# A one-core DLRM tower: thirteen tables picked by matmul instead of fourteen, one more gathered, and layer 1 of tile 2 placed ahead of tile 3's dot products

## The chip, the cores and the metric

The kernel runs on one core of one Trainium2 chip. The metric is the device time of one execution in microseconds (us). Before the change it is 122.72 us, the median of 3 runs (122.5 to 123.34).

## The reference, cut to what matters

For 512 samples the reference looks up one row of 128 floats in each of 26 tables, puts the sample's dense vector in front, takes all 351 dot products of pairs among these 27 vectors, and runs a three-layer network on dense vector, dot products and dense vector again.

```python
e = jnp.stack([tbl_0[ids[:, 0]], ..., tbl_25[ids[:, 25]]], axis=1)        # 512 x 26 x 128
combined = jnp.concatenate([dense[:, None, :], e], axis=1)                 # 512 x 27 x 128
dots = jnp.einsum('bnd,bmd->bnm', combined, combined)[:, TRIU_I, TRIU_J]   # 351 pairs
h = jnp.concatenate([dense, dots, dense], axis=1)
h = jnp.maximum(h @ W_top1 + b_top1, 0.0)                                  # 607 -> 512
h = jnp.maximum(h @ W_top2 + b_top2, 0.0)                                  # 512 -> 256
y = h @ W_top3                                                             # 256 -> 1
```

Twelve of the tables have 1000 rows, seven have 1250, six have 12500 and one has 125000.

## The kernel before

**Two ways to look up.** Rows come to the core either by an indirect DMA from GpSimd ("gathered": 12 tables, 4 tiles of 128 samples, so 48 gathers of 128 rows), or by matmul ("picked": 14 tables, the twelve of 1000 rows and two of 1250). A picked table is loaded whole. Its rows are cut into chunks of 128; for each chunk a selector (`onehot`, 128 rows by 512 samples, 1.0 where the sample's id is the row) is multiplied with the chunk. So that nothing of float32 is lost, the table is split into a high part (`table_hi`, a copy by ScalarE, L378) and a low part (`table_lo`, a subtraction by VectorE, L522), and each chunk takes two matmuls, high (L610) and low (L620). Two tables go side by side as two lanes, so a chunk is four matmuls of 512 columns.

**Passes.** The work is a list of passes of two lanes. A table of 1250 rows doesn't fit eight chunks; the pair of long tables has a pass 0 of two chunks (rows 1024 on) and a pass 1 of eight, both with the same ids and the same sums. Passes 2 to 7 are the twelve short tables, eight chunks each. In a full pass VectorE makes seven selectors for both lanes (L509, by comparison of `ids_row` with a row number), and ScalarE makes the eighth as an absolute distance (L397) and a Relu (L405). There is one set of eight selector buffers: a selector of the next pass waits until the low matmuls have read its buffer (`chunk_done`). `ORDER` says in which order a pass goes through its chunks; before it is 2 to 7, then 0 and 1. TensorE does the whole high half of a pass, then (at some passes) transposes, then the low half, which waits for the split (`lo_ready`). `LO_AFTER` says which tables VectorE splits after which pass's selectors. ScalarE moves the finished sums to `cols`, the array of all 27 vectors by sample, and does the splits into the high part one pass ahead.

**SyncE's queue** holds, in order: ids row 0 (512 KB, both lanes), the tables of passes 0 and 1, ids row 1, the tables of pass 2, the dense features, the weights of layer 2; then each pass's tables once a buffer is free (`lo_ready`), each ids row once its buffer is, and last the weights of layer 1, in the buffers of the tables.

**Gathers.** GpSimd issues gather k = 12 t + n in order of tile t and table n. The first 20 are free; from then on every fifth waits for the high half of a pass (`hi_used`), from number 41 they wait for dots: gather 41 until tile 1's dots are done, gather 45 until tile 2's (`PAUSES`). From 41 on each has a memset of a scratch tile in front (`breath`). TensorE in turn waits in front of tile 0's dots until the gathers up to 40 have landed, and in front of tile 2's until those up to 44 have (`LANDED`, L652). Gathered rows lie samples by features; TensorE transposes them in groups of up to four tables (`turn`, L648) and ScalarE or VectorE moves a group to `cols` (L347, L378).

**Dots and layers.** For each tile, 128 small matmuls (L682) in two halves give the dot products in the PSUM tensor `dots_ps` (four banks, two of which serve as sums in every other pass). ScalarE and VectorE move them into `z`, each by two sweeps of eight copies (`evacuate`, `under`, `over`, L355); tile 0's are moved in two parts, the other tiles' once both halves are done. Then come layer 1 with its dense part (L700) and its main part (L709, 32 matmuls in four blocks), layer 2 (L723, sums in spare columns of `acc_ps`, for tiles 2 and 3 in `turn_ps`) and layer 3 (L733). The order on TensorE is written out by hand at the end of the program: rest of the turns of tile 1, dots 0, dense part 0, turns of tile 2, dots 1, turn; layer 1 and 2 of tile 0; dots 2 with layer 3 of tile 0 and two turns of tile 3 between its halves; dense part, layer 1 and 2 of tile 1; two turns; dots 3 with layer 3 of tile 1 between; dense part, layer 1 and 2 of tile 2; and the same of tile 3. While the columns of tile 3 are moved to `z`, TensorE has all of tile 2's layer 1 to do. ScalarE and VectorE have lists of their own in the same spirit.

## Time and profile before

| | before |
|---|---|
| median of 3 runs | 122.72 us (122.5 to 123.34) |
| profiled execution: time / span | 122.84 us / 121.0 us |
| TensorE busy (matmuls) | 106.1 us, 88% |
| VectorE busy | 85.4 us, 71% |
| ScalarE busy | 78.1 us, 65% |
| GpSimd busy | 56.2 us, 46% |
| DMA moved | 16.97 MB |

The profile is of one execution. Its span runs from the first to the last event that it records; the time around it is a little longer. PE is TensorE, PEld its weight loads, DVE VectorE, ACT ScalarE, POOL GpSimd, SP SyncE. Busy shares are averages over stages that differ: the passes fill about the first 66 us, the rest is dots and layers. Starts of matmuls are recorded and their ends modelled, so a row's duration overlaps the next row's start.

### The profile page before, as it was taken

Reading aid. Unit: us, or ns where it says so; the run is one execution under the profiler, and the core shown is the slowest. Engines: PE = TensorE matmul, PEld = TensorE weight load, DVE = VectorE, ACT = ScalarE, POOL = GpSimd, SP = SyncE. Lnnn points to the kernel's source line nnn. Section 1 sums busy time; section 2 is a strip of 40 time slices with the busy share of each in tenths; the row PEclk is TensorE's granted clock in tenths of the full one; section 3 lists DMA queues with packets and bytes.
Section 4 is the critical chain, followed back from the end, with each engine's and each line's share of the span. In section 5 each row is a group of like instructions: output and inputs, shape, how many; then the busy total and the mean of one; then the engine's idle time right before and its main releaser. Section 6 shows DMA issues by size and latency. Waiting matters only on the chain. (4 is left out here: it accounts for less than half of the span.)

```text
span 121.0 us, 2635 instructions
## 1 busy us (share of the span) xinstructions
PE 106.1 (88%) x1036; PEld 92.2 (76%) x1036; DVE 85.4 (71%) x170; ACT 78.1 (65%) x146; POOL 56.2 (46%) x64
## 2 busy tenths in 40 slices
PE   0059999799999999999999997599599979999991
PEld 0045887588888888888888996598589968999990
DVE  5769969999999998998651799787126680476002
ACT  4177367999999899793953599569325490448020
POOL 3477777877778777787760000068103800000000
PEclk9999999999999999999999999999999999999999
DMA  3899999787677887951110000001000100000000
GB/s 112 263 402 392 386 390 385 279 267 279 181 269 238 311 291 234 361 221 47 45 43 22 0 5 0 5 20 47 22 5 5 43 22 5 0 0 8 0 0 1
DMA packets 5582, 16.97 MB, mean 140 GB/s; under 512 B 1473, under 2 KB 1729, under 8 KB 5442
## 3 DMA queue, kind: packets, MB, share of 16 engines
q1 hardware_dynamic: 3890, 13.64, 30.6%
q0 software_dynamic: 1536, 3.15, 9.5%
q8 instruction: 8, 0.13, 0.5%
q10 hardware_dynamic: 144, 0.02, 0.1%
q14 instruction: 4, 0.03, 0.1%
HBM read 16.80 MB, written 0.00 MB: 139 GB/s over the span
## 5 line engine op out<-in xcount | busy, mean ns | idle before, releaser
L337 POOL DMA_INDIRECT rows<-tbl,ids_sb x48 | 53.0, 1103 | 16.8 <-issue 12.1
L509 DVE TENSOR_SCALAR onehot<-ids_row,row_number 128x1024 fp32r<-128x1024 int32 x49 | 33.6, 754 | 2.4 <-PE acc_ps L620 1.8
L355 DVE COPY z<-dots_ps 30x128 f32<-30x128 f32 (+5 forms) x80 | 21.0, 263 | 5.9 <-PE dots_ps L682 3.8
L378 ACT ACTIVATE z<-dots_ps 30x128 f32<-30x128 f32 (+5 forms) x80 | 19.7, 246 | 8.3 <-PE dots_ps L682 7.2
L610 PE MATMUL acc_ps<-onehot,table_hi 128*128 128x512 f32 x68 | 17.7, 413 | 7.5 <-ACT table_hi L378 7.5
L610 PEld LDWEIGHTS acc_ps<-onehot,table_hi 128*128 128x128 f32 x68 | 13.4, 201 | 10.9 <-issue 7.2
L378 ACT ACTIVATE table_hi<-table_raw 128x1024 fp32r<-128x1024 f32 (+1 forms) x16 | 15.1, 981 | 8.5 <-DMA table_raw<-picked_tables 8.5
L682 PE MATMUL dots_ps<-cols 128*64 128x52 f32 x512 | 16.4, 222 | 4.0 <-DVE z L355 2.0
L682 PEld LDWEIGHTS dots_ps<-cols 128*64 128x64 f32 x512 | 15.6, 138 | 5.3 <-issue 2.4
L522 DVE TENSOR_TENSOR table_lo<-table_raw,table_hi 128x1024 fp32r<-128x1024 f32 (+1 forms) x16 | 17.1, 1114 | 1.0 <-ACT table_hi L378 1.0
L620 PE MATMUL acc_ps<-onehot,table_lo 128*128 128x512 f32 x68 | 17.3, 407 | 0.0
L378 ACT ACTIVATE cols<-turn_ps 128x512 f32<-128x512 f32 (+1 forms) x10 | 10.8, 1077 | 9.1 <-PE turn_ps L648 9.0
L620 PEld LDWEIGHTS acc_ps<-onehot,table_lo 128*128 128x128 f32 x68 | 13.2, 196 | 2.8
L709 PE MATMUL acc_ps<-z,table_raw 128*128 128x128 f32 x128 | 15.1, 276 | 0.0
L709 PEld LDWEIGHTS acc_ps<-z,table_raw 128*128 128x128 f32 x128 | 14.6, 192 | 0.2 <-issue 0.2
L335 POOL MEMSET breath<- 128x256 f32 x7 | 2.3, 323 | 23.2 <-PE dots_ps L682 15.8
L610 PE MATMUL dots_ps<-onehot,table_hi 128*128 128x512 f32 x48 | 11.7, 392 | 0.7 <-ACT onehot L405 0.7
L620 PE MATMUL dots_ps<-onehot,table_lo 128*128 128x512 f32 x48 | 11.6, 394 | 0.0
L610 PEld LDWEIGHTS dots_ps<-onehot,table_hi 128*128 128x128 f32 x48 | 8.9, 188 | 3.0 <-ACT onehot L405 1.2
L620 PEld LDWEIGHTS dots_ps<-onehot,table_lo 128*128 128x128 f32 x48 | 8.9, 188 | 1.8
L378 ACT ACTIVATE cols<-acc_ps 128x512 f32<-128x512 f32 (+2 forms) x10 | 9.5, 1080 | 0.7 <-PE acc_ps L620 0.7
L405 ACT ACTIVATE onehot<-distance 128x1024 fp32r<-128x1024 f32 x7 | 7.4, 1062 | 3.3 <-PE dots_ps L620 2.2
(43 smaller groups left out, 76.2 us busy)
## 6 DMA issues: line engine op xcount, KB each, us to landing
table_raw<-picked_tables SPq DMA_DIRECT2D x14, 512.0 KB, 7.5
ids_row<-ids_picked SPq DMA_DIRECT2D x7, 512.0 KB, 5.1
table_raw<-w SPq DMA_DIRECT2D x1, 1536.0 KB, 7.7
rows<-tbl,ids_sb POOLq DMA_INDIRECT x48, 4.4
w_sb<-w SPq DMA_DIRECT2D x1, 512.0 KB, 10.9
table_raw<-picked_tables SPq DMA_DIRECT2D x2, 128.0 KB, 4.5
dense_sb<-dense SPq DMA_DIRECT2D x1, 256.0 KB, 10.0
ids_sb<-ids ACTq DMA_DIRECT2D x1, 24.0 KB, 3.3
```

The source lines that it names most:

```text
L335: nc.gpsimd.memset(breath[:], 0.0).then_inc(breathed, 1)
L337: nc.gpsimd.indirect_dma_start(rows[:, t % GATHER_RING, n, :], None, tables[GATHERED[n]][:, :], index).then_inc(rows_in[t][g], 16)
L355: last = copy(z[QUAD * q:QUAD * q + rows_of, t % 2, :, QUAD * s + b0:QUAD * s + b1], src.rearrange("i b c -> i c b"))
L378: return nc.scalar.activation(dst, src, ACT.Copy)
L405: nc.scalar.activation(onehot[:, ACT_CHUNK], distance[:], ACT.Relu, bias=1.0, scale=-1.0).then_inc(onehot_ready["scalar"], 1)
L509: nc.vector.tensor_scalar(onehot[:, c], ids_row[:, pair % IDS_RING], row_number[first_row][:, c:c + 1], None, ALU.is_equal).then_inc(oneho ...
L522: last = nc.vector.tensor_tensor(table_lo[:, p % 2, i, part], table_raw[:, slot + i, part], table_hi[:, p % 2, i, part], ALU.subtract)
L610: last = nc.tensor.matmul(sums[i], table_hi[:, p % 2, i, c, :], onehot[:, c, i, :], start=first and c == ORDER[p][0], stop=False)
L620: return nc.tensor.matmul(sums[i], table_lo[:, p % 2, i, c, :], onehot[:, c, i, :], start=False, stop=last_one and c == ORDER[p][-1])
L682: last = nc.tensor.matmul(dots_ps[2 * QUAD * g:2 * QUAD * (g + 1), b, :, 0:NODES - 1], two.rearrange("d b n -> d (b n)"), two[:, :, 1:NODE ...
L709: last = nc.tensor.matmul(h1_ps(o), w1_sb[:, c, o * P:(o + 1) * P], z[:, t % 2, c, :], start=False, stop=(c == CHUNKS - 1), skip_group_che ...
```

## The change

Thirteen tables are picked: the twelve short ones and one of 1250 rows. The long one goes alone in pass 0, its rows cut in two halves of 640 (five chunks each), one to a lane, both lanes adding into the same sum; passes 1 to 6 are the twelve short tables. There are 53 chunks where there were 58. Pass 0 reads one lane of ids (256 KB) and two half tables of 320 KB. Its selectors are for one lane: VectorE makes five, splits lane 0, makes three and splits lane 1; ScalarE makes the last two (`make_long`). TensorE goes through lane 0, high and low, then lane 1 (`pick_long`). SyncE's queue is then: ids row 0, both halves, first table of pass 1, ids row 1, second table of pass 1, dense, tables of pass 2, ids row 2, the weights of layer 2, and on as before. `ORDER` becomes 5, 6, 0 to 4, 7.

There are 13 gathered tables and 52 gathers, in groups of 4, 4, 4 and 1 for every tile. The memset in front of late gathers is gone. Gather 38 now waits until tile 0's dots are done, 41 until tile 1's, 45 until tile 2's; in front of tile 0's, 1's and 2's dots TensorE waits until the gathers up to 37, 40 and 44 have landed. Every fifth gather from number 20 still waits for the high half of pass 3, 4, and so on, of which the last is now pass 6. The clearing of the spare slots of `cols` moves from VectorE to GpSimd, in front of its wait for the ids. Turns: dense after pass 1's high half, then (0,0), (0,1), (0,2) with (0,3), and (1,0) with (1,1) in passes 3 to 6; all of tile 0's groups are moved by ScalarE.

On TensorE layer 1 of tile 2 (with its dense part) goes in front of tile 3's dots, with the last two turns of tile 3 between its blocks. So that this can be, layer 2 and 3 of tile 1 have their sums in the upper two banks of `dots_ps`, layer 2 of tile 1 waits until tile 2's columns are moved, and tile 3's dots wait until those sums are read. The lists of ScalarE and VectorE follow.

```diff
+NP = (NUM_PICKED + 1) // 2
+BY_ROWS = sorted(range(NUM_TABLES), key=lambda f: TABLE_ROWS[f])[:NUM_PICKED]
+LONG = BY_ROWS[-1]
+PICKED = [LONG] + BY_ROWS[:-1]
+assert max(TABLE_ROWS[f] for f in BY_ROWS[:-1]) <= P * FULL_CHUNKS and TABLE_ROWS[LONG] <= 2 * LONG_ROWS
+CHUNKS_OF = [LONG_CHUNKS] + [FULL_CHUNKS] * (NP - 1)
 CHUNKS_BEFORE = [sum(CHUNKS_OF[:p]) for p in range(NP + 1)]
-DVE_BEFORE = [sum(DVE_CHUNKS[:p]) for p in range(NP + 1)]
-ACT_BEFORE = [sum(ACT_CHUNKS[:p]) for p in range(NP + 1)]
...
+GROUPS = [range(s, min(s + 4, len(GATHERED))) for s in range(0, len(GATHERED), 4)]
+NG = len(GROUPS)
 GATHER_RING = 3
 
-PICK_TURNS = {NP - 3: [(0, 0)], NP - 2: [(0, 1)], NP - 1: [(0, 2), (1, 0)]}
-DENSE_PASS = 2
+PICK_TURNS = {NP - 4: [(0, 0)], NP - 3: [(0, 1)], NP - 2: [(0, 2), (0, 3)], NP - 1: [(1, 0), (1, 1)]}
+DENSE_PASS = 1
...
-LATE_GATHER = 41
-BREATH = 256
-
-
-PAUSES = {41: 1, 45: 2}
-LANDED = {0: 41, 2: 45}
-
-LO_AFTER = [[0], [1], [2, 3]] + [[p + 1] for p in range(3, NP - 1)] + [[]]
+
+PAUSES = {38: 0, 41: 1, 45: 2}
+LANDED = {0: 38, 1: 41, 2: 45}
+
+LO_AFTER = [[], [1], [2, 3]] + [[p + 1] for p in range(3, NP - 1)] + [[]]
...
-ORDER = [[0, 1] if n == LONG_CHUNKS else [2, 3, 4, 5, 6, 7, 0, 1] for n in CHUNKS_OF]
+ORDER = [list(range(LONG_CHUNKS))] + [[5, 6, 0, 1, 2, 3, 4, 7]] * (NP - 1)
...
+        spare = [dots_ps[:, 8 * i:8 * (i + 1)].rearrange("p b e c -> p (b e c)") for i in range(4)]
+
+        def picked_ps(p):
+
+            sums = [acc_ps[0][:], acc_ps[1][:]] if (NP - 1 - p) % 2 == 0 else spare[0:2]
+            return [sums[0], sums[0]] if p == 0 else sums
...
                 return turn_ps[o][:, 0, :]
+            if t == TILES - 3:
+                return spare[2 + o][:, 0:P]
             return acc_ps[0][:, 3 * P:4 * P] if o == 0 else acc_ps[1][:, P:2 * P]
...
             load_ids_row(0)
-            load_tables(0)
-            load_tables(1)
+            load_table(0, 0)
+            load_table(0, 1)
+            load_table(1, 0)
             load_ids_row(1)
-            load_tables(2)
+            load_table(1, 1)
             sp.dma_start(dense_sb[:], dense).then_inc(dense_in, 16)
-            sp.dma_start(w2_sb[:], w2).then_inc(w2_in, 16)
-            sp.dma_start(last_sb[:], last_weights).then_inc(small_in, 16)
-            for pair in range(IDS_RING, PAIRS):
-                p = FIRST_PASS[pair]
+            load_table(2, 0)
+            load_table(2, 1)
+            for p in range(IDS_RING, NP):
                 if p >= PASS_RING:
                     sp.wait_ge(lo_ready, p - PASS_RING + 1)
-                    load_tables(p)
-                last = LAST_PASS[pair - IDS_RING]
-                sp.wait_ge(onehot_ready["vector"], DVE_BEFORE[last + 1])
-                sp.wait_ge(onehot_ready["scalar"], ACT_BEFORE[last + 1])
-                load_ids_row(pair)
+                    load_table(p, 0)
+                    load_table(p, 1)
+                sp.wait_ge(onehot_ready["vector"], DVE_BEFORE[p - IDS_RING + 1])
+                sp.wait_ge(onehot_ready["scalar"], p - IDS_RING + 1)
+                load_ids_row(p)
+                if p == IDS_RING:
+                    sp.dma_start(w2_sb[:], w2).then_inc(w2_in, 16)
+                    sp.dma_start(last_sb[:], last_weights).then_inc(small_in, 16)
...
+            def make_long():
+
+                act.wait_ge(ids_row_in[0], 16)
+                act.wait_ge(numbers_ready, 5)
+                for j, c in enumerate(ACT_LONG):
+                    nc.scalar.activation(distance[:, j], ids_row[:, 0, 0], ACT.Abs,
+                                         bias=minus_row_long[:, c:c + 1]).then_inc(distance_ready, 1)
+                act.wait_ge(distance_ready, len(ACT_LONG))
+                nc.scalar.activation(onehot[:, ACT_LONG[0]:ACT_LONG[-1] + 1, 1], distance[:], ACT.Relu, bias=1.0,
+                                     scale=-1.0).then_inc(onehot_ready["scalar"], 1)
...
-            for t in range(TILES):
-                if t + 1 < TILES:
-                    evacuate(t + 1, 0, 0)
-                activate1(t)
-                if t + 1 < TILES:
-                    evacuate(t + 1, 0, 2)
-                activate2(t)
-                if t == 0:
-                    move_group(3, 0)
-                if t == 1:
-                    move_group(3, 2)
+            evacuate(1, 0, 0)
+            activate1(0)
+            evacuate(1, 0, 2)
+            activate2(0)
+            move_group(3, 0)
+            evacuate(2, 0, 0)
+            activate1(1)
+            evacuate(2, 0, 2)
+            activate2(1)
+            move_group(3, 2)
+            activate1(2)
+            evacuate(3, 0, 0)
+            activate2(2)
+            evacuate(3, 0, 2)
+            activate1(3)
+            activate2(3)
...
+            dve.wait_ge(numbers_ready, 5)
+            dve.wait_ge(ids_row_in[0], 16)
+            make_long(0, range(LONG_CHUNKS))
+            split_long(0).then_inc(long_lo_ready, 1)
+            make_long(1, [c for c in range(LONG_CHUNKS) if c not in ACT_LONG])
+            split_long(1).then_inc(lo_ready, 1)
+            for p in range(1, NP):
...
-            for t in range(TILES):
-                if t >= 1:
-                    move_y(t - 1)
-                if t == 1:
-                    move_group(3, 1)
-                if t + 1 < TILES:
-                    under(t + 1, 0, 1)
-                    over(t + 1, 0, 1)
-                    under(t + 1, 0, 3)
-                activate1(t)
-                if t + 1 < TILES:
-                    over(t + 1, 0, 3)
-                activate2(t)
-                if t == 1:
-                    move_group(3, 3)
-            move_y(TILES - 1)
+
+            def first_three(t):
+                under(t, 0, 1)
+                over(t, 0, 1)
+                under(t, 0, 3)
+
+            first_three(1)
+            move_group(2, 3)
+            activate1(0)
+            over(1, 0, 3)
+            activate2(0)
+            move_y(0)
+            first_three(2)
+            activate1(1)
+            over(2, 0, 3)
+            move_group(3, 1)
+            activate2(1)
+            move_y(1)
+            move_group(3, 3)
+            activate1(2)
+            first_three(3)
+            activate2(2)
+            over(3, 0, 3)
+            move_y(2)
+            activate1(3)
+            activate2(3)
+            move_y(3)
...
+            def pick_long():
+
+                for i in range(2):
+                    pe.wait_ge(hi_ready, i + 1)
+                    for c in range(LONG_CHUNKS):
+                        if i == 1 and c in ACT_LONG:
+                            pe.wait_ge(onehot_ready["scalar"], 1)
+                        else:
+                            pe.wait_ge(onehot_ready["vector"], i * LONG_CHUNKS + c + 1)
+                        last = high(0, i, c, start=(i == 0 and c == 0), stop=False)
+                    if i == 0:
+                        pe.wait_ge(long_lo_ready, 1)
+                        for c in range(LONG_CHUNKS):
+                            low(0, i, c, stop=False)
+                    else:
+                        last.then_inc(hi_used, 1)
+                        pe.wait_ge(lo_ready, 1)
+                        for c in range(LONG_CHUNKS):
+                            low(0, i, c, stop=(c == LONG_CHUNKS - 1)).then_inc(chunk_done, 1)
...
+                if t == TILES - 1:
+                    for engine in ("scalar", "vector"):
+                        pe.wait_ge(h2_ready[engine], TILES - 2)
+                    pe.wait_ge(y_moved, TILES - 2)
...
+                if t == TILES - 3:
+                    for engine in ("scalar", "vector"):
+                        pe.wait_ge(z_ready[engine], 2 * pieces_before(t + 2))
...
-            for t in range(TILES):
-                if t >= 1:
-                    layer1_dense(t)
-                if t + 1 == TILES:
-                    layer3(t - 1)
-                layer1(t, range(H1_ACT))
-                layer1(t, (H1_ACT,))
-                layer2(t)
-                if t == 0:
-                    def between():
-                        layer3(0)
-                        turn(3, 0)
-                        turn(3, 1)
-                    dots(2, between)
-                if t == 1:
-                    turn(3, 2)
-                    turn(3, 3)
-                    dots(3, lambda: layer3(1))
-            layer3(TILES - 1)
+            turn(2, 3)
+            layer1(0, range(H1_ACT))
+            layer1(0, (H1_ACT,))
+            layer2(0)
+
+            def between():
+                layer3(0)
+                turn(3, 0)
+
+            dots(2, between)
+            layer1_dense(1)
+            layer1(1, range(H1_ACT))
+            layer1(1, (H1_ACT,))
+            turn(3, 1)
+            layer2(1)
+            layer1_dense(2)
+            layer3(1)
+            layer1(2, range(2), ends=False)
+            turn(3, 2)
+            layer1(2, range(2, H1_ACT))
+            turn(3, 3)
+            layer1(2, (H1_ACT,))
+            dots(3)
+            layer2(2)
+            layer1_dense(3)
+            layer3(2)
+            layer1(3, range(H1_ACT))
+            layer1(3, (H1_ACT,))
+            layer2(3)
+            layer3(3)
```

## Rows read from the trace of the kernel before

**Rows 1.** The page's head

```profile
span 121.0 us, 2635 instructions
```

**Rows 2.** The chain of waits in order of time (start us, us, what)

```profile
84.11 2.44 DMA rows<-tbl,ids_sb
...
104.53 1.09 PE acc_ps L700 x8
105.62 3.57 PE acc_ps L709 x32
...
112.42 3.77 PE acc_ps L709 x32
```

**Rows 3.** Table by stretch (length; TensorE's busy time; granted clock; DMA share; GB/s)

```profile
5.00:10.00 5.00, 2.73 (x7) 1.00 1.01 386
```

**Rows 4.** Timeline of TensorE, 0 to 60 us (start, us, what, idle before it)

```profile
7.27 2.05 PE L610 MATMUL acc_ps<-onehot,table_hi 128*128 128x512 f32 x4 [7.27 <-ACT table_hi L378]
9.12 1.91 PE L620 MATMUL acc_ps<-onehot,table_lo 128*128 128x512 f32 x4
11.25 4.27 PE L610 MATMUL acc_ps<-onehot,table_hi 128*128 128x512 f32 x16 [0.23 <-ACT table_hi L378]
15.36 3.79 PE L620 MATMUL acc_ps<-onehot,table_lo 128*128 128x512 f32 x16
...
27.77 3.79 PE L610 MATMUL acc_ps<-onehot,table_hi 128*128 128x512 f32 x16
31.40 3.79 PE L620 MATMUL acc_ps<-onehot,table_lo 128*128 128x512 f32 x16
```

**Rows 5.** Timeline of ScalarE, 4 to 27 us

```profile
5.36 0.42 ACT L378 ACTIVATE table_hi<-table_raw 128x256 fp32r<-128x256 f32 x1 [2.87 <-DMA table_raw<-picked_tables]
6.75 0.42 ACT L378 ACTIVATE table_hi<-table_raw 128x256 fp32r<-128x256 f32 x1 [0.98 <-DMA table_raw<-picked_tables]
...
13.17 1.06 ACT L378 ACTIVATE table_hi<-table_raw 128x1024 fp32r<-128x1024 f32 x1 [1.97 <-DMA table_raw<-picked_tables]
```

**Rows 6.** Timeline of VectorE, 4 to 27 us

```profile
7.88 4.72 DVE L509 TENSOR_SCALAR onehot<-ids_row,row_number 128x1024 fp32r<-128x1024 int32 x7
12.52 2.35 DVE L522 TENSOR_TENSOR table_lo<-table_raw,table_hi 128x1024 fp32r<-128x1024 f32 x2
16.08 4.80 DVE L509 TENSOR_SCALAR onehot<-ids_row,row_number 128x1024 fp32r<-128x1024 int32 x7 [1.21 <-PE acc_ps L620]
```

**Rows 7.** Timeline of TensorE, 58 to 121 us

```profile
61.37 1.03 PE L648 MATMUL turn_ps<-identity,rows 128*128 128x128 f32 x8
...
66.89 3.94 PE L682 MATMUL dots_ps<-cols 128*64 128x52 f32 x128
...
76.90 2.08 PE L682 MATMUL dots_ps<-cols 128*64 128x52 f32 x64 [1.78 <-DVE z L355]
...
86.64 2.08 PE L682 MATMUL dots_ps<-cols 128*64 128x52 f32 x64 [1.23 <-DMA rows<-tbl,ids_sb]
...
99.92 2.08 PE L682 MATMUL dots_ps<-cols 128*64 128x52 f32 x64 [0.76 <-DVE cols L347]
```

**Rows 8.** Timeline of GpSimd, the last gathers before the pause

```profile
59.34 1.02 POOL L337 DMA_INDIRECT rows<-tbl,ids_sb  x1 [0.30 <-issue]
...
62.31 0.94 POOL L337 DMA_INDIRECT rows<-tbl,ids_sb  x1 [0.70 <-PE turn_ps L648]
```

**Rows 9.** The gathers' line, durations in ns (shortest, median, longest)

```profile
L337 POOL DMA_INDIRECT rows<-tbl,ids_sb x48: 940/1020/1970, 4.4 to 96.0; - x48
```

**Rows 10.** Timeline of VectorE, 56 to 121 us

```profile
104.58 3.64 DVE L355 COPY z<-dots_ps 30x128 f32<-30x128 f32 x12 [1.74 <-PE dots_ps L682]
...
109.55 1.22 DVE L355 COPY z<-dots_ps 8x128 f32<-8x128 f32 x4
```

**Rows 11.** Timeline of ScalarE, 56 to 121 us

```profile
108.34 0.49 ACT L466 ACTIVATE h<-acc_ps 128x384 f32<-128x384 f32 x1 [1.54 <-PE acc_ps L709]
108.85 2.25 ACT L378 ACTIVATE z<-dots_ps 30x128 f32<-30x128 f32 x8
```

More of the change, by code:

```diff
@@ L154, in moved_count @@
 def moved_count(engine, tile, group):
-    return sum(mover(t, g) == engine for t, g in GROUP_AT if (t, g) <= (tile, group))
+    return sum(mover(t, g) == engine for t in range(tile + 1) for g in range(NG)
+               if (t, g) <= (tile, group))
 def pieces_of(t):
@@ L596, in pick @@
             def pick(p):
[L598 to L599 removed]
                 pe.wait_ge(hi_ready, 2 * p + 2)
[L601 to L604 removed]
+                if p >= 2:
+                    pe.wait_ge(picked_moved, 2 * p - 3)
+                for k, c in enumerate(ORDER[p]):
@@ L605, in pick @@
                     if c == ACT_CHUNK:
[L606 removed]
+                        pe.wait_ge(onehot_ready["scalar"], p + 1)
                     else:
[L608 removed]
+                        pe.wait_ge(onehot_ready["vector"], DVE_BEFORE[p] + k + 1)
                     for i in range(2):
[L610 to L611 removed]
+                        last = high(p, i, c, start=(k == 0), stop=False)
```

241 lines of the change are left out of this document (112 added, 129 removed).

## The prediction

> **What bounds the kernel now.** I read the page first, for the span of 121.0 us [rows 1] and for the list of busy times, in which TensorE stands first. The chain of waits, followed back from the end, says which part is strictly serial: it reaches back to a gather at 84.11 and from there is almost all TensorE, with layer 1, layer 2 and the dots in one line [rows 2]. The timelines by engine tell the rest. From pass 2 on, TensorE runs its passes end to end, a half of sixteen matmuls in 3.63 us (27.77 to 31.40), a full pass in 7.25 us [rows 4]. VectorE spends nearly the same on a pass: seven selectors in 4.84 us or a little less (4.80 here) and a split of two tables in 2.35 us, 7.2 us in all [rows 6]. So two engines are full while the passes run, and a pass that goes takes 7.25 us with it only if neither comes late to the next one. After the passes TensorE has small waits at the dots: 1.78, 1.23 and 0.76 us [rows 7].
>
> **Front, what goes.** Before, passes 0 to 7 hold 58 chunks, after, passes 0 to 6 hold 53. A chunk is four matmuls, so 20 matmuls of 0.227 us go, 4.5 us of TensorE: one full pass less (7.25 us), and pass 0 with 20 matmuls in place of 8 (2.7 us more).
>
> **Front, pass 0.** The first matmul waited for both short tables at 6.75 plus 0.42 us of splitting [rows 5]; now it needs only the first lane's table. Bytes queued ahead of that landing are 0.59 MB (256 KB of ids, 320 KB of table) against 0.64 MB before, which landed at 5.36, so I take 5.2, and a split of 128x640 between the 0.42 us of 256 columns and the 1.06 us of 1024 [rows 5]: 0.74. First matmul at 6.15. The eight matmuls of pass 0 before ran at (9.12 - 7.27)/4 = 0.46 us each with their inputs there [rows 4], twice the later 0.227. At that pace lane 0 (ten matmuls) ends at 10.75. The next sixteen took 4.11 us, 11.25 to 15.36, 0.48 more than later ones, so the pace rose at about 12.1, 4.9 us after the first matmul, and I keep that interval. Lane 1's high part is over by 12.1 (ScalarE's two selectors come after the second split, two distances and a Relu, about 10.4), its low part at 13.2, the first chunk of it at 12.5. Bound below: full pace at once gives that first chunk at 11.1; bound above: full pace only at the hour of before gives 12.95. The profile's granted clock says 1.00 (2.4 GHz) for that stretch [rows 3]; the pace doesn't fit it, and I go by the pace. The Trainium skill (TensorE: Matmul & The Clock Gate, Part 1) says that the array's default is half clock until activity releases it; the trace agrees in pace, not in its clock column. By the rule the first chunk is at 12.5, by the clock column at 11.1, which would make the end 0.8 us earlier.
>
> **Front, pass 1.** Before, its selectors used the ids already there and chunks 2 to 7 of a fresh buffer, so VectorE was done with them at 12.6 [rows 6] and TensorE began the low half at 15.36 [rows 4]. After, they need their own ids row, 1.95 MB down the queue. Between 0.77 MB at 6.75 and 2.82 MB at 13.17 the queue brought 0.32 MB a us [rows 5], so it lands at 10.4. Chunks 5 and 6 can be made at once; the other five reuse buffers of pass 0, and the first comes free at 12.5. Five at 0.69 us: done at 16.05. The split takes 2.35: the low half starts at 18.45, 3.1 us later than before. The second table of pass 1 lands at about 12.0 (2.47 MB) and is hidden behind that. Pass 2: first selector one chunk after 18.45, at 19.0; seven to 23.85; splits of passes 2 and 3, 4.7 us, to 28.55; selectors of pass 3 to 33.4; TensorE's last two chunks then end its high half at 34.35. Before, the same point was 31.40 [rows 4]. So 2.95 us of the 7.25 are given back, because VectorE's chain starts late and has no slack.
>
> **From there to the dots.** Before, 31.40 to 66.89, that is 35.49 us [rows 4, 7]. After, one pass less and two transposes more (26 for 24, 0.12 us each: low half and 16 transposes took 66.89 - 61.37 = 5.52 us [rows 7]): 28.5 us, so TensorE could begin tile 0's dots at 62.85. But these dots now wait until gathers 0 to 37 have landed, and gather 35 waits for the high half of the last pass, over at 57.7. The gather so released before started 0.94 us after that point (62.31 against 61.37 [rows 7, 8]); a gather takes 0.30 + 1.02 us [rows 8] and lands 2.44 us after its start [rows 2]: 57.7 + 0.55 to 0.94 + 2 x 1.32 + 2.44 + 0.1 gives 63.4 to 63.8. I take 63.6. The dots start 3.3 us earlier than before. ScalarE has moved its sums in time (a slack of some 2 us at pass 5, by its list); moved over to GpSimd, the clearing of the spare slots lies in its wait for the ids and costs nothing, about 1 us without that cover.
>
> **Back part**, counted from D, the start of tile 0's dots; before it is 121.0 - 66.89 = 54.1 us.
> - The second half of tile 1's dots started at D + 10.0, after a wait for tile 0's columns [rows 7]. Now gathers 38 to 40 wait for tile 0's dots (D + 3.9) and tile 1's dots wait for their landing: 0.6 + 2 x 1.32 + 2.44 + 0.1 puts it at D + 9.65. The halves run at D + 9.65 and D + 11.65: 1.6 us lost.
> - Tile 2's dots follow four gathers. Before, dots to dots was 78.9 to 86.64. Without the memsets it is 0.6 + 3 x 1.32 + 2.44 + 0.1 = 7.1 us, 0.6 us won. They start at D + 20.75 against D + 19.75.
> - Layer 2 of tile 1 now writes into the dots' own banks, so it waits for all of tile 2's columns. ScalarE does its first half after the dots, its second only after the activation that follows three blocks of layer 1. From the end of the dots: 1.09 + 3/4 of 3.57 [rows 2] + 0.2 + 0.49 + 2.25 + 0.1 = 6.7 us (0.49 the activation, 2.25 the eight copies behind it [rows 11]); TensorE has 1.09 + 3.57 + 0.45 (four transposes) = 5.1 us to do. 1.6 us lost.
> - The wait of 0.76 us in front of tile 3's dots [rows 7] goes: the last groups are turned between the blocks of layer 1 of tile 2. One more transpose, 0.1.
> - Tile 3's columns: before, 7.9 us of other work (104.53 to 112.42 [rows 2]) stood between the dots of tile 3 and its layer 1. Layer 1 of tile 2, with its dense part 1.09 + 3.57 us, has moved in front, so 3.3 us are left, and VectorE needs 3.64 + 1.22 us for its sixteen copies [rows 10] and about 0.5 for an activation between them and the handing over: 5.4 us. 2.1 us lost, 0.1 of rounding between.
>
> Sum: 1.0 + 1.6 - 0.8 + 0.1 + 2.1 + 0.1 = 4.1. End: 63.6 + 54.1 + 4.1 = 121.8, 0.8 above the profiled span of 121.0. The profiled execution took 122.84, the median is 122.72; the shift on the median gives 123.5 us.
>
> **Rivals.**
> (a) Faster, 0.20. One mechanism: pass 1's selectors are not as late. The price of being late is 2.95 us at pass 3; the change is faster by over 1% from the point where it falls under 0.9. For: TensorE at full pace at once gives 0.8 back, ids landing before 9 us some more, and ORDER starts with chunks free of pass 0. Against: the pace of the first eight matmuls, and five of seven chunks bound to pass 0. It gives 119.5 to 121.5, taken as 121.2.
> (b) TensorE falls to its slow pace, 0.15. Between the transposes of tile 2 and tile 1's dots it would idle from D + 5.8 to D + 9.65, 3.8 us; its longest wait before, once it ran, is 1.78 [rows 7]. At the pace seen at the start for 4.9 us it would do half the work: up to 2.4 us, at least 1. 124.5 to 125.9. The Trainium skill (same page and part) has idleness bring the half clock back; by it this gap is the place.
> (c) Gathers take longer, 0.20. Three groups of dots hang on the landing of a run of gathers; some gathers before took up to 1.97 us in place of 1.02 [rows 9]. One long one in each of the three runs is 0.5 to 0.9 each: 124.5 to 125.2.
> My forecast, 0.45: 122.2 to 124.2 by itself.
>
> **How the numbers follow.** About 1% is what a measurement can tell from no change. Faster: (a), 0.20. Slower: (b) and (c), 0.35. Within 1%: 0.45. The range 121.1 to 125.2 cuts a part of (a) and of (b).
>
> **What would show it.** First matmul near 6.2, pass 1's low half near 18.4, pass 3's high half over near 34.3, tile 0's dots at 63.6, a gap of nearly 4 us before tile 1's dots ended by a gather, a wait of 1.6 us at layer 2 of tile 1 for ScalarE's columns, and 2 us in two pieces ahead of layer 1 of tile 3, for VectorE. I am wrong if the front gives over 5 us, or if the dots of tile 1 don't wait.

## The result: slower, and the profile after

| | before | changed |
|---|---|---|
| median of 10 runs | 122.54 us | 127.51 us (124.69 to 127.84) |
| ratio | | 1.0228, 95% interval 1.0179 to 1.0277 |
| profiled execution: time / span | 122.84 / 121.0 us | 124.84 / 123.1 us |
| tile 0's dots begin (D) / D to the end | 66.89 / 54.1 us | 64.00 / 59.1 us |
| mean granted clock of the profiled execution | 1.00 | 0.986 |

The ratio compares the executions near each kernel's lowest; by medians the changed kernel is 4.1% slower, because of its twelve executions seven lay at 127.0 to 127.8 us. All twelve have a mean granted clock of 0.986 or less (0.959 the lowest); before stood at 0.998 to 1.00 in every execution of the later comparisons. The profiled execution is one of the three at 0.986 (124.7 to 125.3 us); those at 127 us and over have 0.973 or less, so more time at the lower clock, and no trace of them was kept.

The page's head and its clock row, to be read beside [rows 1]:

```profile
span 123.1 us, 2593 instructions
...
PEclk9999999999999999999999985999999999999999
```

There is one dip in the clock row, at the 27th and 28th slice. TensorE's timeline of the changed kernel, the front, which answers to [rows 4]:

```profile
7.66 2.47 PE L640 MATMUL acc_ps<-onehot,table_hi 128*128 128x512 f32 x5 [7.66 <-ACT table_hi L384]
9.93 2.08 PE L643 MATMUL acc_ps<-onehot,table_lo 128*128 128x512 f32 x5
11.85 1.31 PE L640 MATMUL acc_ps<-onehot,table_hi 128*128 128x512 f32 x5
...
19.15 3.92 PE L643 MATMUL dots_ps<-onehot,table_lo 128*128 128x512 f32 x16 [0.64 <-DVE table_lo L549]
...
35.00 0.60 PE L709 MATMUL turn_ps<-identity,rows 128*128 128x128 f32 x4
```

Pass 0 starts at 7.66. Its first five matmuls go at 0.45 us each, the next five at 0.38 in the mean (some slow, some fast), the last ten at 0.23. The low half of pass 1 starts at 19.15 after a wait for VectorE's split, and the high half of pass 3 is over at 35.00, where before was at 31.40. The back, which answers to [rows 7]:

```profile
64.00 3.94 PE L749 MATMUL dots_ps<-cols 128*64 128x52 f32 x128 [0.41 <-DMA rows<-tbl,ids_sb]
...
73.38 5.30 PE L749 MATMUL dots_ps<-cols 128*64 128x52 f32 x128 [3.48 <-DMA rows<-tbl,ids_sb]
...
97.29 2.05 PE L794 MATMUL dots_ps<-h,w_sb 128*128 128x128 f32 x16 [1.52 <-ACT z L384]
...
113.17 0.60 PE L804 MATMUL turn_ps<-h,last_sb 128*1 128x128 f32 x4 [1.34 <-DVE h L597]
114.42 3.81 PE L776 MATMUL acc_ps<-z,table_raw 128*128 128x128 f32 x32 [0.65 <-DVE z L361]
```

Every wait that was forecast is there: 3.48 us for the landing of gather 40, 1.52 us in front of layer 2 of tile 1 (97.29), 1.34 and 0.65 us in front of layer 1 of tile 3. But the 128 dots of tile 1 take 5.30 us where they took 3.94 in tile 0. The table by stretch, all engines (length; busy time of TensorE, its weight loads, VectorE, ScalarE, GpSimd; granted clock; DMA), which answers to [rows 3]:

```profile
70.00:72.00 2.00, 0.00 (x0) 0.00 (x0) 1.83 (x9) 1.86 (x10) 1.36 (x2) 1.00 0.18 49
72.00:74.00 2.00, 0.62 (x12) 0.65 (x14) 1.85 (x9) 1.89 (x8) 0.00 (x0) 0.75 0.13 33
74.00:76.00 2.00, 2.00 (x44) 2.00 (x41) 0.97 (x1) 0.62 (x1) 0.00 (x0) 0.50 0.00 0
76.00:78.00 2.00, 2.00 (x67) 2.00 (x66) 0.00 (x0) 0.00 (x0) 0.00 (x0) 0.89 0.03 8
```

TensorE stands idle from 69.9 to 73.38, and the clock falls from 1.00 to 0.50 (1.2 GHz): the 0.75 of the stretch from 72 to 74 puts the fall at about 73.0, shortly before the dots begin. It is back at 2.4 GHz before 78. That is the mechanism of rival (b).

The span is 2.1 us longer than before. Tile 0's dots begin 2.9 us earlier, and from there to the end it takes 5.0 us more: 1.4 of slower dots and 3.6 of waits.

### The profile page after: what moved, and what is told of

Its sections match the earlier page's. It is cut to its first block, busy times and chain, and to the rows that moved or that the text cites. A ratio compares the mean times of both kernels' runs of the same rounds, so it can differ in the third digit from the quotient of the medians.

```text
span 123.1 us, 2593 instructions
## 1 busy us (share of the span) xinstructions
PE 104.1 (85%) x1020; PEld 90.0 (73%) x1020; DVE 79.2 (64%) x167; ACT 77.3 (63%) x146; POOL 58.7 (48%) x64
## 4 chain that ended last, share of the span: by engine, by line
PE 65%; DVE 12%; DMA 9%; ACT 7%; issue 4%; POOL 2%; SPq 0%; DVEq 0%
PE dots_ps L749 14%; PE dots_ps L643 9%; PE acc_ps L640 9%; PE acc_ps L776 8%; PE acc_ps L643 8%; PE dots_ps L640 6%; ACT z L384 5%; DMA table_raw<-picked_tables 4%; DMA rows<-tbl,ids_sb 4%; DVE onehot L536 4%; DVE table_lo L549 4%; DVE z L361 3%; PE turn_ps L709 3%; PE acc_ps L767 2%; POOL rows L343 2%
## 5 line engine op out<-in xcount | busy, mean ns | idle before, releaser
L343 POOL DMA_INDIRECT rows<-tbl,ids_sb x52 | 56.7, 1090 | 39.9 <-PE dots_ps L749 20.6
L536 DVE TENSOR_SCALAR onehot<-ids_row,row_number 128x1024 fp32r<-128x1024 int32 x42 | 28.5, 746 | 3.8 <-PE acc_ps L643 2.0
L361 DVE COPY z<-dots_ps 30x128 f32<-30x128 f32 (+5 forms) x80 | 21.0, 263 | 12.5 <-PE dots_ps L749 9.7
L640 PE MATMUL acc_ps<-onehot,table_hi 128*128 128x512 f32 x58 | 15.1, 412 | 7.7 <-ACT table_hi L384 7.7
L384 ACT ACTIVATE cols<-turn_ps 128x512 f32<-128x512 f32 (+1 forms) x12 | 12.5, 1057 | 13.3 <-PE turn_ps L709 13.3
L640 PEld LDWEIGHTS acc_ps<-onehot,table_hi 128*128 128x128 f32 x58 | 11.4, 199 | 10.0 <-issue 7.6
L384 ACT ACTIVATE table_hi<-table_raw 128x1024 fp32r<-128x1024 f32 (+1 forms) x14 | 13.7, 1012 | 5.6 <-DMA table_raw<-picked_tables 5.5
L643 PE MATMUL acc_ps<-onehot,table_lo 128*128 128x512 f32 x58 | 15.1, 411 | 0.4 <-DVE table_lo L549 0.4
L549 DVE TENSOR_TENSOR table_lo<-table_raw,table_hi 128x1024 fp32r<-128x1024 f32 x12 | 14.0, 1210 | 0.0
L643 PEld LDWEIGHTS acc_ps<-onehot,table_lo 128*128 128x128 f32 x58 | 11.4, 200 | 3.2 <-DVE table_lo L549 0.8
L353 DVE COPY cols<-turn_ps 128x512 f32<-128x512 f32 (+1 forms) x6 | 4.4, 738 | 6.3 <-PE turn_ps L709 6.2
```

What stands on the lines that cost most here:

```text
L343: nc.gpsimd.indirect_dma_start(rows[:, t % GATHER_RING, n, :], None, tables[GATHERED[n]][:, :], index).then_inc(rows_in[t][g], 16)
L353: copy(cols[:, t * P:(t + 1) * P, n0:n1].rearrange("d b n -> d n b"), bank[:, 0:n1 - n0, :]).then_inc(turned_moved[engine], 1)
L361: last = copy(z[QUAD * q:QUAD * q + rows_of, t % 2, :, QUAD * s + b0:QUAD * s + b1], src.rearrange("i b c -> i c b"))
L384: return nc.scalar.activation(dst, src, ACT.Copy)
L536: nc.vector.tensor_scalar(onehot[:, c], ids_row[:, p % IDS_RING], row_number[:, c:c + 1], None, ALU.is_equal).then_inc(onehot_ready["vecto ...
L549: last = nc.vector.tensor_tensor(table_lo[:, p % 2, i, part], table_raw[:, slot + i, part], table_hi[:, p % 2, i, part], ALU.subtract)
```

## The experiments

Theories at the start. T1: the structure costs what was added up (+0.8 us), and TensorE's clock, which falls when it idles before tile 1's dots, costs the rest. T2: the dots are slowed by something beside them (gathers, copies), the clock column only accompanies it. T3: the pair of waits around gathers 38 to 40 is needed, because gathers beside dots cost as much. Later T4 came in: the moment at which the pace rises in pass 0 moves the whole kernel. Extra matmuls in these kernels go to a place that nothing reads; their results are never used. The profile counts two matmuls for each of them. Each time stands beside runs of the kernel before on the same chip (medians of 122.8 to 123.0 us); the changed kernel itself was not run again beside them.

**1. TensorE kept busy in the gap.**

```diff
             turn(2, 1)
+            for _ in range(17):
+                nc.tensor.matmul(acc_ps[1][:, 3 * P:4 * P], identity[:], dense_t[:, 0:P],
+                                 start=False, stop=False, skip_group_check=True)
             dots(1)
```

> The changed kernel with 17 extra matmuls (never read) on TensorE between the transposes of tile 2 and tile 1's dots, so that the wait of 3.5 us for the landing of gather 40 stays but TensorE is busy in it. Clock theory: granted clock 1.00 throughout, tile 1's dots take 3.9 us in place of 5.3, the span falls by 1.3 us from 123.1 to about 121.8, time about 123.6, and the executions lie close together, none at 127.5. Rival, the dots are slowed by the gathers or by the copies that run beside them: tile 1's dots stay at 5.3 us and the executions stay spread from 124.7 to 127.8.

Measured: 124.82 us (ratio 1.0163, 1.0118 to 1.0208); four executions, three at 124.2 to 124.9 with clocks of 0.998 to 1.00, one at 127.49 with 0.986. TensorE's timeline:

```profile
64.59 3.94 PE L749 MATMUL dots_ps<-cols 128*64 128x52 f32 x128 [0.39 <-DMA rows<-tbl,ids_sb]
...
70.33 3.96 PE L820 MATMUL acc_ps<-dense_t,identity 128*128 128x128 f32 x34
74.22 3.94 PE L749 MATMUL dots_ps<-cols 128*64 128x52 f32 x128
...
104.50 4.34 PE L749 MATMUL dots_ps<-cols 128*64 128x52 f32 x128
```

The wait for the gather is as long as before (the extra matmuls end where the dots begin) and tile 1's dots take 3.94 us. Copies and gathers run beside them as they did, so T2 is out. From D to the end it is 58.4 us; the prediction had 58.2. Of the 58.4, 0.4 are at tile 3's dots, which take 4.34 us here and not 3.94, at a granted clock of 1.00; why was not found. The time missed the expectation of 123.6 by 1.2 us, mainly because D came 0.6 us later (64.59) and because of these 0.4. And one execution still lost clock and time somewhere else.

**2. The same waits in the kernel before.**

```diff
-PAUSES = {41: 1, 45: 2}
-LANDED = {0: 41, 2: 45}
+PAUSES = {38: 0, 41: 1, 45: 2}
+LANDED = {0: 38, 1: 41, 2: 45}
```

> The kernel before with the changed kernel's pauses put in: gather 38 waits for tile 0's dots, tile 1's dots wait for the landing of gather 40, tile 0's for gather 37 only. Clock theory: TensorE idles over 3 us before tile 1's dots, the granted clock falls to 0.50 in them, span 121.0 + 1.5 + 1.3 = 123.8 (time 125.6), and some executions are about 2.7 us above that. Rival, the wait alone with no clock: 122.5 (time 124.3), executions close together.

Measured: 124.96 us (1.0211, 1.0157 to 1.0266); three of four executions with a clock of 0.986 (124.4, 125.6, 125.6), the profiled one with 0.999 (124.33):

```profile
76.53 3.94 PE L682 MATMUL dots_ps<-cols 128*64 128x52 f32 x128 [3.81 <-DMA rows<-tbl,ids_sb]
```

A gap of 3.81 us, and in this execution the dots behind it take 3.94. The wait alone costs 1.5 us (span 122.5, time 124.3), as the rival had it. So the gap does not always bring the fall: the expectation of 0.50 in the dots failed for the profiled execution. The two executions at 125.6 are where the clock theory had them, the one at 124.4 has the lower mean clock and lost no time by it. No trace of these three was kept, so where their clock fell is not shown. None was 2.7 us above that, as the expectation had for some.

**3. Gather 38 and tile 1's dots freed.**

```diff
-PAUSES = {38: 0, 41: 1, 45: 2}
-LANDED = {0: 38, 1: 41, 2: 45}
+PAUSES = {41: 1, 45: 2}
+LANDED = {0: 38, 2: 45}
```

> The changed kernel without gather 38's wait for tile 0's dots and without tile 1's dots' wait for landed gathers. Theory that this pair of waits is the loss: tile 0's dots start at 64.0 as before, tile 1's halves 6.2 and 10.0 us later, no gap over 2 us, clock 1.00; span 123.1 - 1.5 (wait) - 1.3 (clock) = 120.3, time about 122.1, close together. Rival, gathers beside dots slow the dots: tile 0's dots take over 4.5 us in place of 3.9 and the gain falls under 2 us.

**4. All gathers and dots freed of each other.**

```diff
-PAUSES = {38: 0, 41: 1, 45: 2}
-LANDED = {0: 38, 1: 41, 2: 45}
+PAUSES = {}
+LANDED = {}
```

> The changed kernel with no gather waiting for dots and no dots waiting for landed gathers (other waits stay). If gathers beside dots cost nothing, gathers 38 to 51 run on from 62.5 to 80 us, tile 0's dots start 0.3 us earlier, tile 2's lose their last wait, and the span is 0.3 to 0.7 us below the kernel that frees only gather 38: 119.7 to 120.0. If gathers disturb dots, tile 0's or tile 1's dots take longer than 3.9 us and the span is no lower, or higher.

Measured: 122.73 us (0.9983, 0.9948 to 1.0018) and 122.04 us (0.9927, 0.9899 to 0.9954). Gathers 38 to 40 now run beside tile 0's dots, and these take 3.94 us in both: T3 is out for this part, the waits bought nothing. From D to the end both have 56.5 us, 2.6 less than the changed kernel; freeing the later gathers too gained nothing behind D. Yet the profiled execution of the first ends at 121.8 where 120.3 was expected, and three of ten executions of the second took 124.0 to 124.5 with a clock of 0.986 and the rest 121.3 to 122.4. Two executions that differ only in front, the kernel of 3 and then that of 4:

```profile
7.85 2.47 PE L640 MATMUL acc_ps<-onehot,table_hi 128*128 128x512 f32 x5 [7.85 <-ACT table_hi L384]
...
12.26 2.04 PE L640 MATMUL acc_ps<-onehot,table_hi 128*128 128x512 f32 x5
...
20.38 3.93 PE L643 MATMUL dots_ps<-onehot,table_lo 128*128 128x512 f32 x16 [0.64 <-DVE table_lo L549]
...
65.30 3.94 PE L749 MATMUL dots_ps<-cols 128*64 128x52 f32 x128 [0.53 <-DMA rows<-tbl,ids_sb]
```

```profile
7.58 2.47 PE L640 MATMUL acc_ps<-onehot,table_hi 128*128 128x512 f32 x5 [7.58 <-ACT table_hi L384]
...
11.36 1.31 PE L640 MATMUL acc_ps<-onehot,table_hi 128*128 128x512 f32 x5
...
18.67 3.92 PE L643 MATMUL dots_ps<-onehot,table_lo 128*128 128x512 f32 x16 [0.64 <-DVE table_lo L549]
...
63.11 3.94 PE L749 MATMUL dots_ps<-cols 128*64 128x52 f32 x128
```

In the first the five matmuls of lane 1's high half take 2.04 us, so the slow pace lasted into them, to about 13.8; in the second they take 1.31, the pace rose before 11.4. The low half of pass 1 then begins 1.7 us apart, and tile 0's dots 2.2 us apart (0.5 of it a wait for gather 37). That is T4. Where the three slower executions of the second kernel lost clock and time was not seen.

**5. TensorE kept busy ahead of pass 0.**

```diff
             pe.wait_ge(identity_ready, 1)
+            for _ in range(14):
+                nc.tensor.matmul(turn_ps[0][:, 0, :], identity[:], identity[:], start=True, stop=True)
             pick_long()
```

> The changed kernel with 14 extra matmuls (never read) on TensorE ahead of pass 0, while it waits for the first table. If the slow pace of the first matmuls is what makes pass 0, and with it VectorE's selectors of pass 1, late: pass 0's matmuls take 0.23 us each in place of 0.46, VectorE begins chunk 0 of pass 1 at 12.1 in place of 13.4, the low half of pass 1 starts near 17.8 in place of 19.15, tile 0's dots near 62.7 in place of 64.0. Rival, pass 1 is bound by the landing of its ids row and tables and by ScalarE: its low half stays within 0.3 us of 19.15.

Measured: 126.26 us (1.0248, 1.0194 to 1.0302). TensorE's timeline, front and back:

```profile
7.31 1.43 PE L640 MATMUL acc_ps<-onehot,table_hi 128*128 128x512 f32 x5
8.62 1.43 PE L643 MATMUL acc_ps<-onehot,table_lo 128*128 128x512 f32 x5
...
17.46 3.94 PE L643 MATMUL dots_ps<-onehot,table_lo 128*128 128x512 f32 x16 [0.53 <-DVE table_lo L549]
...
62.40 3.94 PE L749 MATMUL dots_ps<-cols 128*64 128x52 f32 x128 [0.58 <-DMA rows<-tbl,ids_sb]
...
71.85 6.56 PE L749 MATMUL dots_ps<-cols 128*64 128x52 f32 x128 [3.55 <-DMA rows<-tbl,ids_sb]
...
86.11 2.08 PE L749 MATMUL dots_ps<-cols 128*64 128x52 f32 x64 [1.27 <-DMA rows<-tbl,ids_sb]
...
115.07 5.44 PE L776 MATMUL acc_ps<-z,table_raw 128*128 128x128 f32 x32 [0.65 <-DVE z L361]
```

The front does what T4 says: pass 0 at 0.23 to 0.26 us a matmul, the low half of pass 1 at 17.46 in place of 19.15, tile 0's dots at 62.40. Yet the ratio is no better than the changed kernel's (the median is, 126.26 for 127.51), and the profiled execution is slower (127.11 us), because it lost the clock twice, and longer:

```profile
70.00:72.00 2.00, 0.15 (x3) 0.71 0.13 33
72.00:74.00 2.00, 2.00 (x41) 0.50 0.00 0
74.00:76.00 2.00, 2.00 (x43) 0.50 0.04 8
...
113.00:115.00 2.00, 0.60 (x4) 1.00 0.00 0
115.00:117.00 2.00, 1.93 (x10) 0.55 0.04 8
```

Tile 1's dots take 6.56 us, 2.6 more than at full clock, and layer 1 of tile 3 takes 5.44 us where it takes 3.8: 1.6 more. This second place was in no rival: the two waits for tile 3's columns, with only layer 3's four matmuls between them (TensorE busy for 0.60 us of two). They do not always bring a fall either: the same two waits stand in the profiled executions of the changed kernel and of experiments 1, 3 and 4, and layer 1 of tile 3 takes 3.81 us in all of them. The chain of waits of the same execution shows a third thing:

```profile
82.44 3.48 DMA rows<-tbl,ids_sb
```

Gather 44 landed 3.48 us after its start, not 2.44 as in [rows 2], and tile 2's dots waited 1.27 us for it (86.11), 0.9 more than in the changed kernel.

**6. Both idle stretches filled.** The 17 extra matmuls of experiment 1, and these:

```diff
             layer1_dense(3)
+            for _ in range(6):
+                nc.tensor.matmul(acc_ps[1][:, 3 * P:4 * P], identity[:], dense_t[:, 0:P], ...)
             layer3(2)
+            for _ in range(3):
+                nc.tensor.matmul(acc_ps[1][:, 3 * P:4 * P], identity[:], dense_t[:, 0:P], ...)
             layer1(3, range(H1_ACT))
```

> The changed kernel with extra matmuls (never read) in both stretches in which TensorE idles longest: 17 in front of tile 1's dots, 6 and 3 around layer 3 of tile 2. The waits stay. If the clock alone makes the executions differ by up to 3 us, all of them now lie between 123.5 and 125.0 (what is left is when the pace rises in pass 0), none at 127.5, mean granted clock 0.997 or more in each. Rival: some still take 127 with a clock of 0.986 or less.

Measured: 125.08 us (1.0179, 1.0123 to 1.0235), six executions at 124.3 to 125.6, all with a clock of 1.00. Three of the six lie above the 125.0 that was expected, the highest by 0.6; none is near 127.5, where seven of the changed kernel's twelve were. So it is the clock that makes 127.5 of 125.1, by medians. The profiled one again has a late landing, 3.80 us, with 1.59 us of waiting; first its chain of waits, then TensorE's timeline:

```profile
81.43 3.80 DMA rows<-tbl,ids_sb
```

```profile
85.43 2.08 PE L749 MATMUL dots_ps<-cols 128*64 128x52 f32 x64 [1.59 <-DMA rows<-tbl,ids_sb]
...
104.96 3.64 PE L749 MATMUL dots_ps<-cols 128*64 128x52 f32 x117
108.76 0.56 PE L749 MATMUL dots_ps<-cols 128*64 128x52 f32 x11 [0.16 <-issue]
...
112.03 1.50 PE L850 MATMUL acc_ps<-dense_t,identity 128*128 128x128 f32 x12
...
114.82 3.76 PE L776 MATMUL acc_ps<-z,table_raw 128*128 128x128 f32 x32
```

The late landing costs 1.2 us (a wait of 1.59 where the others have 0.36). Tile 3's dots take 0.4 us longer than in the changed kernel, in two pieces, at a clock of 1.00; experiment 1 has the same 0.4, and the profiled executions without the 17 extra matmuls have not. The nine around layer 3 cost nothing. By this estimate the profiled execution, 125.15 us, would be at 123.5 without the two losses.

**7. The old order, all waits kept.** Layer 1 of tile 2 back behind tile 3's dots.

```diff
-            turn(3, 1)
-            layer2(1)
-            layer1_dense(2)
-            layer3(1)
-            layer1(2, range(2), ends=False)
...
-            dots(3)
-            layer2(2)
...
+            for t in range(TILES):
+                if t >= 1:
+                    layer1_dense(t)
...
+                layer1(t, range(H1_ACT))
+                layer1(t, (H1_ACT,))
...
+                layer2(t)
...
+                if t == 1:
+                    turn(3, 2)
+                    turn(3, 3)
+                    dots(3, lambda: layer3(1))
```

The sums of layers 2 and 3 of tile 1 go back to their old places, and the lists of ScalarE and VectorE follow.

> The changed kernel, all its waits of gathers and dots kept, with layer 1 of tile 2 back behind tile 3's dots. The new order may be what covers the last of the seven gathers after tile 2's dots. Then tile 3's dots wait 3 us or more for the landing and moving of the last groups, and what the old order wins behind them is spent in front: tile 3's dots begin at 101 to 102 in place of 105.0, and 21.1 us follow in place of 18.1: span within 1 us of 123. Rival, the new order is pure loss: span 120.5 or less.

Measured: 127.33 us (1.0378, 1.0306 to 1.0450), all four executions with a clock of 0.959, span 125.7. Timeline and stretches of TensorE:

```profile
73.42 6.62 PE L733 MATMUL dots_ps<-cols 128*64 128x52 f32 x128 [3.60 <-ACT z L382]
...
101.10 0.66 PE L697 MATMUL turn_ps<-identity,rows 128*128 128x128 f32 x4 [2.19 <-DMA rows<-tbl,ids_sb]
...
103.09 3.56 PE L733 MATMUL dots_ps<-cols 128*64 128x52 f32 x64 [0.51 <-DVE cols L351]
```

```profile
100.00:102.00 2.00, 0.66 (x4) 1.00 0.23 66
...
104.00:106.00 2.00, 2.00 (x43) 0.50 0.00 0
```

The gap of 3.60 us in front of tile 1's dots is there as before; the profile puts its end down to a copy of ScalarE here. Tile 3's dots wait 3.2 us in three pieces (2.19, 0.50 and 0.51) for the last of seven gathers, and the clock falls there too (first half 3.56 us in place of 2.08). Tile 1's dots lose 2.7 us by the clock and tile 3's 1.5. The expectation, within 1 us of 123, missed: the span is 125.7, and without any loss of clock it would be 121.5. From D to the end, without such losses, it is 57.6 us, and in the changed kernel 57.7 (59.1 less 1.4), so with all guards in place the order makes no difference. With seven gathers that start only after tile 2's dots the old order has a hole in front of tile 3's dots, and the new one moves it behind them.

**8. The old order, gathers free.** Both edits together (4 and 7), and the second group of tile 3 is turned between the halves of tile 2's dots again, where 7 left it behind layer 1 of tile 1.

> Thirteen tables picked as in the changed kernel, but layer 1 of tile 2 back behind tile 3's dots (the old order and the old places of layer 2's sums), and no gather waits for dots. Against the kernel that has the new order and free gathers (span 119.6, tile 0's dots to the end 56.5 us): if the new order costs what the waits in front of layer 2 of tile 1 (1.5) and of layer 1 of tile 3 (2.0) show, the end is about 3.3 us nearer to tile 0's dots, 53.2 us, and the span is 116.3, time 118.1. Rival, the waits only move and TensorE finds others: 55 us or more from tile 0's dots to the end.

**9. The same with the extra matmuls of 5 ahead of pass 0.**

> The same with the 14 extra matmuls ahead of pass 0. If the two add: span about 115, time 117, and the executions closer together than those without the extra matmuls, since the moment at which the pace rises no longer matters. Rival: the front gains nothing (low half of pass 1 not earlier) and it equals the kernel without them.

**10. Fourteen tables, gathers free.** The kernel before with `PAUSES` and `LANDED` empty and no memsets.

> The kernel before (fourteen picked, old order) with no gather waiting for dots, no dots waiting for landed gathers and no memsets. It loses the wait of 1.2 us in front of tile 2's dots in favour of the columns' 0.4, and nothing else: span 120.2 to 120.5, time 122.0 to 122.3. If gathers beside dots cost something, it is no faster than before.

**11. The same with the 14 extra matmuls ahead of pass 0.**

> The kernel before with free gathers and the 14 extra matmuls ahead of pass 0. With only 8 matmuls in pass 0 the slow pace costs the fourteen-table front little: tile 0's dots 0.3 to 0.8 us earlier than 66.25, time 120.7 to 121.2. The comparison with the thirteen-table kernel in the same state (117.41) then is what the thirteenth table alone brings: 3.3 to 3.8 us. Rival, the slow pace costs both fronts the same, 1 us or more: below 120.3.

Measured, and where the dots of tile 0 begin:

| | time | ratio (95%) | D | D to end |
|---|---|---|---|---|
| 8: thirteen, old order, free | 118.85 us | 0.9674 (0.9625 to 0.9723) | 63.07 | 53.6 |
| 9: the same, kept busy at the start | 117.41 us | 0.9555 (0.9509 to 0.9600) | 62.07 | 53.6 |
| 10: fourteen, free | 121.31 us | 0.9848 (0.9802 to 0.9894) | 66.25 | 53.7 |
| 11: fourteen, free, kept busy | 121.29 us | 0.9893 (0.9846 to 0.9940) | 65.94 | 53.7 |

```profile
63.07 3.94 PE L733 MATMUL dots_ps<-cols 128*64 128x52 f32 x128
...
95.57 2.08 PE L733 MATMUL dots_ps<-cols 128*64 128x52 f32 x64 [1.01 <-ACT cols L382]
```

The order theory holds (53.6 us behind D against 53.2 expected, 118.85 us in time against 118.1; a wait of 1.01 us stays in front of tile 3's dots): with free gathers the new order costs 2.9 us behind D (56.5 in experiment 4). Kernel 9 beats the kernel before and the changed one, and its four executions lie within 0.5 us. The slow start costs the thirteen-table front 1.0 us at D and 1.4 in time, the fourteen-table front 0.3 at D and nothing in time; there TensorE stands 1.19 us in front of pass 1 for a table's high part, and pass 1 starts at 10.92 where it starts at 10.93 without the extra matmuls. With free gathers and the old order on both sides (8 with 10), picking one table less brings 3.2 us at D and 2.5 us in time; 9 with 11, on two chips, 3.9 us in both, where 3.3 to 3.8 were expected. Kernels 9 and 11 came out within 0.4 us of their expected times (117, and 120.7 to 121.2). Kernel 10 was expected at 122.0 to 122.3 and took 121.31; D came 0.6 us earlier than before, and from D to the end it gains 0.4. Of kernel 11's ten executions four have a clock of 0.986 and 122.4 to 123.0 us, the others 120.7 to 121.4; its profile shows no wait over 1.8 us, so where those four lose it wasn't seen.

**12. The new order alone, in the kernel before.**

> The kernel before with nothing changed but layer 1 of tile 2 placed in front of tile 3's dots. Two waits of TensorE arise, 1.5 us in front of layer 2 of tile 1 and 1.3 + 0.65 us in front of layer 1 of tile 3, and the 0.76 in front of tile 3's dots goes: span 121.0 + 2.8 = 123.8, time 125.6. Where the granted clock falls to 0.50 in the last one, layer 1 of tile 3 takes 5.4 us in place of 3.8 and the execution ends 1.6 us later still.

Measured: 126.08 us (1.0260, 1.0179 to 1.0341), span 124.3; three executions at 126.0 with clock 1.00, one at 128.20 with 0.986.

```profile
98.45 2.05 PE L752 MATMUL dots_ps<-h,w_sb 128*128 128x128 f32 x16 [1.96 <-ACT z L384]
...
114.39 0.60 PE L762 MATMUL turn_ps<-h,last_sb 128*1 128x128 f32 x4 [1.33 <-DVE h L576]
115.64 3.81 PE L734 MATMUL acc_ps<-z,table_raw 128*128 128x128 f32 x32 [0.65 <-DVE z L361]
```

The waits are 1.96, 1.33 and 0.65 us. The first is larger than in the changed kernel by 0.44 us, the time of the transposes that fill a part of it there. The span grows by 3.3 us, 2.8 were expected; from D to the end it grows by 3.8 (57.9 for 54.1). The one execution at 128.2 is 2.1 us above the others, and a fall in front of layer 1 of tile 3 cost 1.6 in experiment 5; its trace wasn't kept, so where it lost clock is not shown.

## Why the prediction was wrong

It forecast 123.5 us, within 1% of before. The step that failed is the pace of TensorE behind the gap at tile 1's dots: the sum has the gap and puts the loss of clock at nothing, because the longest wait before was 1.78 us. Its steps, one by one.

- **First matmul at 6.15**: 7.66. The bytes ahead in the queue did not set the landing: VectorE had its ids at 6.06 and ScalarE its first table at 6.82, although less lay ahead than at 5.36 before [rows 5]; what set it stays open. The interval to the rise of the pace failed as well: the five matmuls from 9.93 to 11.85 are about four slow ones (0.43 us) and one fast, so the pace rose at about 11.6, 3.9 us after the first matmul and not 4.9. The two errors partly cancel (chunk 0 of pass 1 begun at 13.42, forecast 12.5). Both belong to a term whose spread was not in the forecast: reckoned in the same way the rise came at about 10.6 us in experiments 4 and 8 and at about 13.8 in experiment 3, and D followed. Full pace at once was priced at 0.8 us; it brought 1.6 at D in experiment 5 and 1.0 in experiment 9.
- **Pass 1 and VectorE's chain**: right in mechanism. Low half at 19.15 (18.45), end of pass 3's high half at 35.00 (34.35). 3.6 of 7.25 us given back, 2.95 forecast.
- **Tile 0's dots held by gather 37**: right, 64.00 with a wait of 0.41 us (63.6).
- **Tile 1's dots at D + 9.65**: right, D + 9.38.
- **Layer 2 of tile 1, 1.6; tile 3's columns, 2.1**: 1.52 and 1.99. (The terms of the first add up to 6.8 for ScalarE, not 6.7; it changes nothing.)
- **Back part 58.2 from D at full clock**: 58.4 in experiment 1, where only the gap at tile 1 was filled, 0.4 of it the unexplained part of tile 3's dots.
- **Rival (b)**, 0.15 and one place: this is where the sum failed. Tile 1's dots took 5.30 us in place of 3.94, and 3.94 with the gap filled (experiment 1). The price of 1 to 2.4 us was about right: 1.4 here, but 2.6 and 2.7 in experiments 5 and 7, above its upper end. It should have been the forecast. That the longest wait before was 1.78 us says nothing against a fall at 3.5. A second place, the waits of 1.34 and 0.65 us at tile 3 which the forecast itself had, was not weighed at all; where the clock fell there it cost 1.6. In the Trainium skill (TensorE: Matmul & The Clock Gate, Part 1) TensorE has two rates and idleness brings the lower one back; the stretches above, 1.00 and 0.50, agree, and experiment 2 shows a gap of 3.81 us without a fall.
- **Rival (c)**: a late landing of a single gather (3.48 and 3.80 us) in place of long issues. It is in two of the profiled executions, at 0.9 and 1.2 us (experiments 5 and 6). The changed kernel's profiled execution has none; its share in the others wasn't isolated.

The sum: 123.5 forecast; 125.1 with the clock held up; 127.5 with the clock as it falls, by medians. In the profiled execution with the clock held up the difference to the forecast is a late landing (1.2 us) and the slower dots of tile 3 (0.4), which come with the extra matmuls; D and the rest came out as forecast, within 0.2 us each. That its front and its landings were so near is in part luck: D lay between 63.1 and 65.3 us in the profiled executions of experiments 1, 3, 4 and 6, which share the front. In the other five executions these parts weren't separated. The change removes 4.5 us of TensorE's work and gets 2.9 us of it at tile 0's dots; three waits of 1.5 to 2 us behind them, less what is won elsewhere, cost 3.6. The clock takes 1.4 more in the profiled execution and 2.4 by medians. Where the executions at 127 us and over lost the rest is not shown: a longer fall at tile 1 and a second one at tile 3, as in experiment 5, would fit, but no trace of the changed kernel has them.

## What to carry to other kernels

A wait on TensorE costs its own length and then the pace of what stands behind it: where a schedule opens a gap like the ones here (3.5 to 3.8 us whole, or two waits with a few matmuls between), give the work behind it a price at half clock, and try matmuls that nothing reads in the hole before trusting any other explanation. Guards between transfers and matmuls (waits until landed, pauses) are worth one run without them; here they cost 2.6 us from tile 0's dots on in the changed kernel, clock included, and together with the memsets 1.5% of the old one (0.4 us of it from tile 0's dots on), and bought nothing that showed. When resources are traded (one more gather each tile for a pass of TensorE), look for what the longer chain of gathers will hold up.

## What the runs showed of the hardware that was not expected

- The clock column says 1.00 from the start (the changed kernel and experiment 5 alike), while the first matmuls run at 0.45 to 0.46 us, twice 0.227. Fourteen small matmuls from 1.97 or 1.98 us on, while the first table is on its way, let pass 0 run at 0.23 to 0.26 us a matmul (experiments 5 and 9).
- A fall of the clock needs no unbroken idleness: in experiment 5, 0.60 us of work between waits of 1.35 and 0.65 us did not prevent it. Nor is a gap certain to bring it: 3.81 us did not in experiment 2, 3.48 us did in the changed kernel.
- Where the chain of waits goes through a late gather of 64 KB (nine profiles), it lands 2.42 to 2.60 us after its start, but for two that took 3.48 and 3.80.
- Gathers beside dots: tile 0's 128 dots take 3.94 us with them (experiments 3 and 4) and without them.
